# The gates' stage dissolved into the first stage and into attention, and attention's steps put in another order

### What does this kernel compute?

```python
# B, S, NH, DH = 16, 256, 16, 32; q = layernorm(x), k = v = context
x_in = concatenate([q, k, v], axis=-1)
ig, fg = x_in @ Wi + bi, x_in @ Wf + bf              # the gates: one number per token and head
log_f_cum = cumsum(log_sigmoid(fg))                  # over the 256 tokens
log_D = where(lower_triangle, log_f_cum[s] - log_f_cum[t] + ig[t], -inf)
max_log_D = max(log_D, over t)
D = exp(log_D - max_log_D)
C = (q k^T / sqrt(DH)) * D
Cn = C / (maximum(abs(C.sum(-1)), exp(-max_log_D)) + 1e-6)
hn = head_norm(Cn @ v) * ln_scale
x = x + tanh(g_xattn) * hn
x = x + tanh(g_ffn) * mixture(layernorm(x))          # router, 16 experts, shared expert
```

### Which lines change?

The gate stage is gone. Its first half (batches 0 to 7) is computed inside the first stage, whose loop is written out: the operations stand as pieces of a generator between the steps of the last pairs and behind them. The masks are made by GpSimd during the first stage, and their second copies by VectorE and ScalarE instead of by DMA. The second half (batches 8 to 15) is computed in attention's tiles 4 to 13, a piece per tile behind the weighings; for that the first 15 tiles are written out where 3 were. All pieces work on one half, 128 by 256, at a time. In attention, each step now begins with the values of the preceding tile; its queries come behind one piece of decay, and `back` behind the second. The diff is cut to its core.

```diff
-def norm_project_stage(nc, g, d):
+def front_stage(nc, g, d):
...
+            for p in (4, 5):
+                store(sp, p)
+            sp.dma_start(g.kT0[:, :, :], d.ctxT[0].rearrange("(c p) t -> p c t", p=P)).then_inc(g.kT_in[0], 16)
+            sp.dma_start(g.ctx0[:, :, :], d.ctx[0].rearrange("(c p) d -> p c d", p=P)).then_inc(g.ctx_in[0], 16)
+            store(sp, 6)
+            for n, _ in enumerate(gates_saved(sp, gt, half, 0, d)):
+                if n == 1:
+                    store(sp, 7)
+            sp.wait_ge(gt.saved, 16 * 4)
+            sp.wait_ge(masks_ready, 2)
+            load_decay(sp, g, d, 0, 0)
             for k in range(2):
                 sp.wait_ge(stored[k], 32 * PAIRS)
-            sp.wait_ge(later_in, 16 * len(later))
+            sp.wait_ge(later_in, 16 * LATER)
...
+            gates = gates_vector(nc, g, gt, half, 0, ch, ((stored[0], 32 * 4), (stored[1], 32 * 4)))
+            def step(p):
+                if p + 1 < PAIRS:
+                    if p + 1 == PAIRS - 1:
+                        next(gates)
+                        next(gates)
+                    measure(p + 1)
+                norm(p)
+                if p == PAIRS - 2:
+                    next(gates)
+                    next(gates)
+            def drain(p):
+                for _ in range(3):
+                    next(gates)
+                for k in range(2):
+                    n = 2 * p + k
+                    dve.wait_ge(xt_ready, n + 1)
+                    nc.vector.tensor_copy(g.qT_all[:, (n - 2) * DC:(n - 1) * DC, :], psT[k][:, :, :])
+                dve.wait_ge(tanh_ready, 1)
+                nc.vector.tensor_scalar(g.coef[:, :], g.coef[:, :], g.tanh[:, 0:1], None, ALU.mult)
+                for _ in gates:
+                    pass
+                for _ in gates_taken(nc, g, dve, gt, 0, turned_to):
+                    pass
+                second_set(dve, nc.vector.tensor_copy, g.amr[1], maskr)
...
         @block.tensor
         def _(pe):
...
+            run(step, fold)
+            pe.wait_ge(kept, 2 * PAIRS)
+            for _ in gates_tensor(nc, g, pe, gt, half, 0, turned_to):
+                pass
         @block.scalar
...
+            gates = gates_scalar(nc, act, gt, half, 0)
+            def step(p):
+                if 1 <= p < PAIRS - 1:
+                    load_c(p + 1, (p + 1) % 2)
+                copy(p)
+                if p == PAIRS - 1:
+                    next(gates)
+                if p >= 1:
+                    keep(p - 1)
+                    if p - 1 == HB // 2 - 1:
+                        store(act, p - 1)
+                sums(p)
+                if p == 3:
+                    act.wait_ge(later_in, 16 * LATER)
+                    nc.scalar.activation(g.tanh[:, :], g.branch[:, :], ACT.Tanh).then_inc(tanh_ready, 1)
+                    nc.scalar.preload_act_table_set("natural_log_exp_and_others")
+                if p == 5:
+                    next(gates)
+            def drain(p):
+                keep(p)
+                for _ in gates:
+                    pass
+                second_set(act, lambda out, rows: nc.scalar.activation(out, rows, ACT.Copy), g.aml[1], maskl)
+            run(step, drain)
...
+def gates_vector(nc, g, gt, h, k, c, arrived, free=None):
+    dve = c.eng
+    nc.vector.memset(h.ones, 1.0)
+    for sem, count in arrived:
+        dve.wait_ge(sem, count)
+    c.link(nc.vector.tensor_scalar(h.f, h.head[:, 1, :], g.bias[:, 1:2], None, ALU.add))
+    yield
+    if free:
+        dve.wait_ge(*free)
+    nc.vector.scalar_tensor_tensor(out=h.poly, in0=h.f, scalar=-1.0, in1=h.f, op0=ALU.mult,
+                                   op1=ALU.max).then_inc(gt.abs_ready, 1)
+    yield
+    dve.wait_ge(gt.e_ready, 2 * k + 1)
+    yield from log1p_exp(nc, c, h.e, h.lu, h.poly, h.mask, (gt.e_ready, 2 * k + 2))
+    yield
+    c.link(nc.vector.scalar_tensor_tensor(out=h.f, in0=h.f, scalar=0.0, in1=h.lu, op0=ALU.min, op1=ALU.subtract))
+    c.link(nc.vector.tensor_tensor_scan(h.F, h.ones, h.f, 0.0, ALU.mult, ALU.add))
+    yield
+    c.link(nc.vector.scalar_tensor_tensor(out=h.am[:, 0, :], in0=h.head[:, 0, :], scalar=g.bias[:, 0:1],
+                                          in1=h.F, op0=ALU.add, op1=ALU.subtract))
+    c.link(nc.vector.tensor_tensor_scan(h.M, h.am[:, 0, :], h.am[:, 0, :], -3.0e38, ALU.max, ALU.max))
+    yield
+    nc.vector.tensor_scalar(h.am[:, 1, :], h.M, -1.0, None, ALU.mult)
+    nc.vector.tensor_tensor(h.m, h.F, h.M, ALU.add).then_inc(gt.exps_go, 1)
+    yield
+    for q in range(2):
+        dve.wait_ge(gt.part_made, 3 * k + q + 1)
+        nc.vector.tensor_tensor(h.rest, (h.am, h.rest)[q], h.parts[q], ALU.subtract).then_inc(gt.rest_ready, 1)
+        yield
...
+def gates_taken(nc, g, dve, gt, k, turned_to):
+    for n in range(3):
+        dve.wait_ge(gt.ex_turned, 3 * k + n + 1)
+        nc.vector.tensor_copy(g.tmE[:, n, k * P:(k + 1) * P], turned_to[n]).then_inc(gt.tm_taken, 1)
+        yield
...
+def gates_scalar(nc, act, gt, h, k):
+    act.wait_ge(gt.abs_ready, k + 1)
+    nc.scalar.activation(h.e, h.poly, ACT.Exp, scale=-1.0).then_inc(gt.e_ready, 1)
+    act.wait_ge(gt.e_ready, 2 * k + 1)
+    nc.scalar.activation(h.lu, h.e, ACT.Ln, bias=1.0).then_inc(gt.e_ready, 1)
+    yield
+    act.wait_ge(gt.exps_go, k + 1)
+    nc.scalar.activation(h.ex[:, 0, :], h.am[:, 0, 0:P], ACT.Exp, bias=h.am[:, 1, P - 1:P])
+    nc.scalar.activation(h.ex[:, 1, :], h.am[:, 1, P:S], ACT.Exp, bias=h.M[:, P - 1:P])
+    nc.scalar.activation(h.ex[:, 2:4, :].rearrange("p a t -> p (a t)"), h.m, ACT.Exp, scale=-1.0).then_inc(gt.exps, 1)
+    nc.scalar.activation(h.parts[0], h.am, ACT.Copy).then_inc(gt.part_made, 1)
+    yield
+    for q in range(1, 3):
+        act.wait_ge(gt.rest_ready, 2 * k + q)
+        nc.scalar.activation(h.parts[q], h.rest, ACT.Copy).then_inc(gt.part_made, 1)
+        yield
...
+def gates_saved(sp, gt, h, k, d):
+    rows = slice(k * P, (k + 1) * P)
+    sp.wait_ge(gt.exps, k + 1)
+    sp.dma_start(d.em.rearrange("b h t -> (b h) t")[rows], h.ex[:, 1, :]).then_inc(gt.saved, 16)
+    for q in range(3):
+        sp.wait_ge(gt.part_made, 3 * k + q + 1)
+        sp.dma_start(d.am[:, q].rearrange("w b h t -> (b h) w t")[rows], h.parts[q]).then_inc(gt.saved, 16)
+        yield
...
-def gate_stage(nc, g, d):
...
 def attention_stage(nc, g, d, sems):
...
-        R0, RPL, LOOPS = 3, 4, 6
+        R0, RPL, LOOPS = 15, 4, 3
...
+        gt, half = g.gates, gate_half(g.gates, g.gates.main[1])
+        GATES_DVE, GATES_ACT, GATES_ACT_END = (4, 5, 6, 7, 8, 9, 10, 12, 13), (6, 11), (12, 13)
+        GATES_PE = (11, 12, 13)
+        turned_to = [psO[:, 0, 264:264 + P]] * 3
...
+                    sp.wait_ge(q_in[0], 16 * 2)
+                    sp.dma_start(half.head, d.gt.rearrange("w b h t -> (b h) w t")[P:2 * P]).then_inc(gt.head_in, 16)
                 sp.wait_ge(filled, decays_done(2 * b - 1))
-                load_decay(b, 1)
+                load_decay(sp, g, d, b, 1)
+                if b == HB - 1:
+                    for _ in gates_saved(sp, gt, half, 1, d):
+                        pass
...
             def values(i, r, out):
                 b, c = batch(i, r), r % 2
+                pe.wait_ge(c_done, 4 * (4 * i + r + 1))
                 if c == 1:
...
                     pe.wait_ge(o_taken, n)
                 pe.wait_ge(state_taken, batch(i, r) + 1)
+                if r in GATES_PE:
+                    next(gates)
                 for gg in range(4):
...
             def step(i, r, is_last):
                 use = lambda j: uses(i, r, j)
-                queries(i, r)
-                for k in range(2):
-                    ring_free(use(LAST2 + k))
-                    decay(i, r, 2 + k, bank(r, LAST2 + k))
-                    if r % 2 == 1 and k == 0:
-                        gather_state(i, r)
                 if r >= 1:
                     ring_free(use(OUT))
                     values(i, r - 1, bank(r, OUT))
+                for k in range(2):
+                    ring_free(use(last2(r) + k))
+                    decay(i, r, 2 + k, bank(r, last2(r) + k))
+                    if k == 0:
+                        if r % 2 == 1:
+                            gather_state(i, r)
+                        queries(i, r)
+                if r >= 1:
+                    back(i, r - 1, use(OUT))
                 if not is_last:
                     ring_free(use(next2(r)))
                     decay(i, r + 1, 0, bank(r, next2(r)))
-                if r >= 1:
-                    back(i, r - 1, use(OUT))
                 if not is_last:
                     ring_free(use(next2(r) + 1))
                     decay(i, r + 1, 1, bank(r, next2(r) + 1))
...
             def step(i, r, is_last):
                 use = lambda j: uses(i, r, j)
-                for k in range(2):
-                    exps(r, 2 + k, use(LAST2 + k), bank(r, LAST2 + k))
-                    if r % 2 == 1 and k == 0:
-                        keep_state(i, r)
```

(125 more changed lines are left out.)

231 lines of the change are left out of this document (54 added, 177 removed).

### What did one profiled run look like?

How to read it: one execution, slowest core, us unless ns; L and a number is a source line. 1 busy time by engine, 2 the same in 40 slices (tenths; PEclk the granted TensorE clock), 3 DMA queues, 4 the chain that set the end, 5 groups by cost and what they waited for, 6 DMA issues and landing times.

```text
span 788.6 us, 20116 instructions
## 1 busy us (share of the span) xinstructions
PE 685.6 (87%) x7407; PEld 597.4 (76%) x7408; DVE 506.3 (64%) x992; ACT 409.3 (52%) x848; POOL 391.4 (50%) x594
## 2 busy tenths in 40 slices
PE   0785069999999886789999999999999999999994
PEld 0553057777777765678889998999999999999993
DVE  4762846777777787966338787533557666676750
ACT  0766246676666665544454232223556666666662
POOL 2111347888878875632111534132246675757654
PEclk9999579999999999999999999999999999999998
DMA  7982363544545721286761313243678787988854
GB/s 247 297 293 69 138 208 110 182 136 152 157 140 181 236 83 54 84 306 240 265 206 54 108 54 107 55 98 105 190 225 225 233 234 244 232 258 219 254 142 57
DMA packets 90726, 135.66 MB, mean 172 GB/s; under 512 B 16720, under 2 KB 44112, under 8 KB 90672
## 3 DMA queue, kind: packets, MB, share of 16 engines
q1 hardware_dynamic: 74128, 107.41, 41.7%
q0 software_dynamic: 7168, 17.04, 11.0%
q10 hardware_dynamic: 9376, 10.49, 4.2%
HBM read 92.32 MB, written 34.21 MB: 160 GB/s over the span
## 4 chain that ended last, share of the span: by engine, by line
PE 65%; DVE 7%; ACT 5%; DMA 4%; issue 2%; POOL 2%; SPq 0%; POOLq 0%; ACTq 0%; DVEq 0%
PE psH L1229 30%; PE psY L1249 15%; PE psO L702 4%; PE psQ L660 4%; PE ring L645 3%; PE ring L670 2%; ACT dec L744 2%; PE ring L676 2%; PE psT L1209 2%; DMA xT<-over13l 1%; DMA out<-ystage,sidx 1%; ACT state L757 1%; DMA amr<-am 1%; PE psR L1276 1%; DVE xl L1478 1%
## 5 line engine op out<-in xcount | busy, mean ns | idle before, releaser
L1229 PE MATMUL psH<-xh,w13h 128*128 128x256 f32 (+1 forms) x768 | 220.5, 287 | 2.8 <-issue 2.8
L1229 PE MATMUL psH<-xh,w13l 128*128 128x256 f32 (+1 forms) x768 | 215.2, 280 | 0.0
L1229 PE MATMUL psH<-xl,w13h 128*128 128x256 f32 (+1 forms) x768 | 214.9, 280 | 0.0
L1721 POOL TENSOR_TENSOR hl<-sg,hh 128x256 fp32r<-128x256 f32 (+1 forms) x96 | 79.4, 833 | 178.2 <-ACT hh L1352 177.7
L1229 PEld LDWEIGHTS psH<-xh,w13h 128*128 128x128 f32 (+1 forms) x768 | 137.8, 179 | 10.9 <-issue 10.0
L1229 PEld LDWEIGHTS psH<-xl,w13h 128*128 128x128 f32 (+1 forms) x768 | 138.0, 180 | 0.8
L1229 PEld LDWEIGHTS psH<-xh,w13l 128*128 128x128 f32 (+1 forms) x768 | 137.8, 179 | 0.0
L1347 ACT ACTIVATE sg<-psH 128x256 f32<-128x256 f32 (+1 forms) x96 | 36.4, 379 | 126.5 <-PE psH L1229 125.8
L1484 DVE TENSOR_TENSOR sg<-sg,psH 128x256 f32<-128x256 f32 (+1 forms) x96 | 39.9, 416 | 94.2 <-ACT sg L1347 94.2
L744 ACT ACTIVATE dec<-ring 128x512 f32<-128x512 f32 x128 | 74.0, 592 | 26.9 <-PE ring L648 26.2
L821 DVE SCALAR_TENSOR_TENSOR dec<-psQ,dec 128x512 f32<-128x512 f32 x128 | 79.3, 680 | 6.9 <-PE psQ L660 6.2
(11 more groups left out here) (224 smaller groups left out, 1397.5 us busy)
## 6 DMA issues: line engine op xcount, KB each, us to landing
raw<-w13T SPq DMA_DIRECT2D x64, 352.0 KB, 4.4
gcT<-ctxT ACTq DMA_DIRECT2D x8, 1024.0 KB, 5.8
kT<-ctxT SPq DMA_DIRECT2D x16, 512.0 KB, 5.6
ctxs<-ctx SPq DMA_DIRECT2D x16, 512.0 KB, 3.7
xn<-xnorm SPq DMA_DIRECT2D x16, 512.0 KB, 4.0
out<-xres SPq DMA_DIRECT2D x16, 512.0 KB, 4.8
raw<-w2T SPq DMA_DIRECT2D x16, 512.0 KB
qst<-qT_all SPq DMA_DIRECT2D x14, 512.0 KB, 6.4
```

Source lines behind the costliest of these rows:

```text
L1229: last = nc.tensor.matmul(psH[m][0:n, v, :], w[wp][:, c, col:col + n], x[xp][:, c, :], start=(c == 0 and k == 0), stop=(c == DC - 1 and k ...
L1721: nc.gpsimd.tensor_tensor(hs[u.p][1][0:n, m, :], sg[0:n, m, :], hs[u.p][0][0:n, m, :].bitcast(F32), ALU.subtract).then_inc(hl_ready, 1)
```

### How long did it take before?

| | us |
|---|---|
| median of 3 runs | 796.8 (792.76 to 797.93) |
| the profiled execution's own time | 790.37 |
| its span in the profile | 788.6 |
| busy in the span: PE, DVE, ACT, POOL | 685.6, 506.3, 409.3, 391.4 |
| first instruction of the gate stage | 77.71 |
| attention's first decay load issued | 102.32 |

### Did it help?

New time over old: 0.9728, so faster.

| | before | after |
|---|---|---|
| median, us | 794.97 (792.76 to 797.93, 4 runs) | 772.52 (770.56 to 775.68, 4 runs) |
| ratio, 95% interval | | 0.9728 (0.9694 to 0.9762) |
| the profiled execution, its span | 790.37, 788.6 | 775.68, 773.9 |
| attention's first decay load issued | 102.32 | 83.52 |
| first matrix multiplication of attention | 104.59 | 86.11 |

The kernel became 22.5 us faster.

A forecast was written before the change was run, and what follows sets the result against it. The prediction took the gate stage, standing alone with VectorE's chain of dependent small operations and TensorE nearly idle, as the bound. Its terms, -21 + 4 - 2 = -19 us, gave 778 us, range 766 to 789 us.

The forecast's parts named there:

- The main cause: Between first stage and attention: the gate stage of 24.6 us, with TensorE almost idle, and one barrier are removed.
- the front part: Ahead of attention: gate stage removed, first half's tail remains, first decay load issued near 81 us; about 21 us saved.
- the second half of the gates: In attention: about 9 us of VectorE work over ten tiles, charged at 4 us.
- the new order: In attention's steps: values between one tile's weighings and the next tile's queries hide the output copy; 0 to 3 us saved.
- The reason given: In attention's tiles: VectorE's four weighings take 2.48 us of a 6.16 us tile, leaving some room for gate work.
- the ring of weighing, values, queries and weighing: In attention's steps: this chain becomes serial, at about 6 us by estimate, as long as the step before.
- The clock: TensorE's granted clock, 0.50 in the gate stage's slices: 1 us counted as saved.
- The feared way to a slower end: In attention: the serial ring with gate operations inserted stretches all 32 steps by 0.8 us, 26 us, giving 802 us; slower: 0.04.

### Why was the prediction right in its direction and sum, and which terms were mis-sized?

**The main cause.** The forecast was that the kernel gains because the gates no longer have a stage in which TensorE stands still. That is what happened: with the gates spread and attention's steps in their old order the kernel took 777.0 us against 794.75 us, 17.75 us less, out of the 22.65 us that the whole change gained in the same comparison (772.1 us). Attention's first multiplication moved from 104.59 to 86.11 us. The forecast of 778 us lay 5.5 us above the 772.5 us measured, a sum of -19 us where -22.5 us came. That the sum came so near is in part luck: the front part gave some 2.5 us less than was booked, the second half of the gates cost some 2 us less, and these two misses nearly cancel; most of the 3.5 us that are left belong to the new order and to scatter.

**The front part, forecast at -21 us, was 18.5 to 18.8 us.** The first decay load was expected near 81 us and was issued at 83.52 us. The mis-sized step is the tail of the first half's gates: their parts have to wait for ScalarE's last projection copies, which wait 1.71 us for a store; the last part waits another 0.95 us because SyncE is issuing the last pair's stores; and its trip to DRAM takes another 1.9 us before anything can read it. The Trainium skill, page "DMA: Bandwidth & Descriptors", section "Anatomy of one DMA — SWDGE (gpsimd) path", gives a fixed cost of about 2.0 us, beside the time of the bytes, to a transfer issued from GpSimd, most of it the receipt of the write; this one was issued by SyncE, and the trace shows 1.9 us from its issue to the load behind it, bytes included. Up to attention's first queries even less of the lead is left, 105.80 - 89.10 = 16.7 us: what GpSimd sets up for attention began with the old decay load and was hidden behind its 1.85 us in flight, and now begins at 86.07 us, behind the load, with TensorE waiting for it until 88.56 us. The rows of the kernel before, which has no such wait:

```profile
102.32 0.21 POOL L879 MEMSET back_w<- 128x132 f32 x1 [5.49 <-POOLq L373]
...
104.59 0.61 PE L645 MATMUL ring<-amr,aml 128*128 128x128 bf16 x4 [5.25 <-DMA amr<-am]
...
105.80 2.10 PE L660 MATMUL psQ<-qst,kT 32*128 32x128 f32 x32
```

**The second half of the gates in attention, forecast at +4 us, cost about 2 us.** With its operations left out and the transfers kept, the kernel took 770.2 us instead of 772.1, 1.9 us less, with runs that overlap. In the profiles the way from attention's first multiplication to the 25th time that VectorE adds a tile's result to x took 168.4 us without the operations and 171.0 us with them, 2.6 us more, in a stretch that two executions of one kernel repeated to the tenth (168.8 twice before, 171.0 twice after). The reason given, that VectorE has room in a tile, held: in the stretch from 140 to 180 us, which holds such pieces, it is busy 34.3 of 40 us. The work itself was read a little low: the 17.75 us, of which half was to go into attention, are VectorE's from 80 to 100 us, and over the whole stage it is busy 18.56 us. Over attention it waited 32.2 us for ScalarE's squares before, and waits 44.1 us for the queries after. With the old order of steps the same way grew from 168.8 to 173.4 us, but 2.5 of these 4.6 us lie ahead of the first addition (20.8 to 23.3 us), where no piece of the second half has run yet; from there to the 25th it is 2.2 us.

**The new order, booked at 0 to 3 us, was worth 3.5 us alone and 4.9 us with the spread gates.** Each step now begins with the values of the preceding tile, and the queries follow; in the old order the queries came first and the values behind two pieces of decay. The forecast held the ring of weighing, values, queries and weighing to be serial and as long as the step before. In the loop that was right, 24.81 against 24.63 us for four tiles, since TensorE's waits for the output copy and for free banks turned into a wait of 16.5 us for ScalarE's exponentials. What failed is that one step was taken for all tiles: the change also writes out the first 15 tiles, and there the new order is the shorter one. It shows undisturbed in the kernel without the second half's operations. The starts of the queries, first in its written-out tiles, then in its loop:

```profile
125.29 1.17 PE L722 MATMUL psQ<-qst,kT 32*128 32x128 f32 x32
131.03 1.17 PE L722 MATMUL psQ<-qst,kT 32*128 32x128 f32 x32
137.35 1.17 PE L722 MATMUL psQ<-qst,kT 32*128 32x128 f32 x32
...
211.18 1.17 PE L722 MATMUL psQ<-qst,kT 32*128 32x128 f32 x32
217.08 1.17 PE L722 MATMUL psQ<-qst,kT 32*128 32x128 f32 x32
223.56 1.17 PE L722 MATMUL psQ<-qst,kT 32*128 32x128 f32 x32
```

Two tiles take 12.06 us written out and 12.38 us in the loop. The old order does not show this; with the gates spread and the old order, two written-out tiles ahead of the gates' pieces take 12.29 us, as long as in the loop (12.3 us):

```profile
101.12 1.17 PE L716 MATMUL psQ<-qst,kT 32*128 32x128 f32 x32
...
113.41 1.17 PE L716 MATMUL psQ<-qst,kT 32*128 32x128 f32 x32
```

So the new order gains some 0.23 us per two tiles where tiles are written out, by estimate 1.6 us over 14 tiles, and loses 0.09 us in the loop. The kernel with the new order alone writes out only three tiles at the start, and its way to the 25th addition is 0.3 us longer than before. Why the loop's tiles are longer was not tried.

Beside the spread gates, 2.4 us of the new order's gain lie ahead of the 25th addition (173.4 to 171.0), 2.1 of them ahead of the first (23.3 to 21.2 us from the first multiplication). There the granted clock between 90 and 100 us is 0.64 with the old order and 0.88 with the new. The two timelines show the queries of the second tile, the old order first:

```profile
94.16 2.09 PE L716 MATMUL psQ<-qst,kT 32*128 32x128 f32 x32
```

```profile
95.49 1.17 PE L719 MATMUL psQ<-qst,kT 32*128 32x128 f32 x32
```

The same 32 multiplications take 2.09 us at the lower clock level and 1.17 us at the higher. Three profiles with the new order beside the spread gates agree in the 21.2 us; of the old order beside them there is one, so that the clock's later rise belongs to the order is not shown. The rest of the 4.9 us cannot be placed: in the last seven tiles the changed kernel's two profiles stand on either side of the old order's (50.3 and 46.3 against 48.1 us), which is scatter. Where the 3.5 us of the order alone come from is not settled either: up to the 25th addition that kernel is 0.3 us slower, and behind it two executions of the kernel before differ from each other by 6.3 us (the last two parts of their spans, 515.2 and 521.6 us).

**The clock, booked at 1 us of gain,** could not be separated, and in attention's first tiles it went the other way. Before, with TensorE idle in the stage that vanished, it stood at its lower level (1.2 GHz, 0.50 granted) up to 100 us and at 0.60 in the next ten; after the change it is 0.50 between 80 and 90 us, 0.88 in the next ten and 1.00 behind. Worked out from these means, with one rise in each, the lower level lasted for 3.4 us behind attention's first multiplication (104.59 us) before and for 6.3 us (86.11 us) after. The Trainium skill, page "TensorE: Matmul & The Clock Gate", section "What's actually happening", says that the throttled state is the default and that activity releases it; the trace agrees in this stretch, with 0.50 where TensorE is busy for 0.00 us. For the first 20 us of the same profile a table by stretch gives 1.00, with 0.55 us of TensorE work, but the multiplications that begin there are slow, as the first of these rows shows beside the same work later:

```profile
19.45 3.47 PE L272 MATMUL gpsT<-ident,gxn 128*128 128x128 f32 x16 [19.45 <-DVE gxn L240]
27.32 1.97 PE L272 MATMUL gpsT<-ident,gxn 128*128 128x128 f32 x16 [1.89 <-DVE gxn L240]
```

The clock records of this trace begin at 22.58 us, so the 1.00 ahead of that is no measurement.

**The feared way to a slower end,** the ring stretching all 32 steps by 0.8 us, did not occur: in the loop a step grew by 0.045 us (0.18 us over four tiles), and the tiles that hold the gates' operations cost 2.6 us together.

### What carries over to other kernels?

A stage in which one engine works through a chain of small dependent operations costs its whole length; cut into pieces and placed where that engine waits anyway, half of this one cost about 2 us. Estimate such a move at its seams and not by the work: the stores that the next stage reads, the buffers that come free last, and the setup that used to hide behind them took back some 8 of the 24.6 us. A new order of steps should be looked at in its first tiles too, and in written-out tiles and the loop apart: here it left the loop's step as it was and shortened the written-out tiles.

### What did the runs show of the hardware?

A wait of TensorE of one to one and a half microseconds was followed by a clock that fell, or not. Near the end of attention a decay load that took 1.85 us at the start is in flight for 8.04 and 8.85 us in the two profiles of the kernel before and for 7.50 and 6.59 us in those of the changed one; the DMA engines move 263 to 359 GB/s in the slices of 5 us from 265 to 280 us in the two profiles of the kernel before. The timeline of the second profile of the kernel before:

```profile
274.52 1.08 PE L676 MATMUL ring<-dec,vals 128*32 128x128 f32 x32
277.12 0.38 PE L645 MATMUL ring<-amr,aml 128*128 128x128 bf16 x4 [1.52 <-DMA amr<-am]
277.44 0.18 PE L648 MATMUL ring<-corner,identb 32*128 32x24 bf16 x1
277.55 1.99 PE L702 MATMUL psO<-back_w,outT 128*128 128x132 f32 x8
```

```profile
268.14 8.85 DMA amr<-am
```

The second fence is the chain of waits of the same profile. Behind a wait of 1.52 us the eight multiplications of `back` take 1.99 us, where they take 1.17 us elsewhere. The first profile of the kernel before has the same wait with 1.06 us and a granted clock of 1.00 behind it; the changed kernel had it with 1.15 us, up to 261.59 us, and a clock of 0.81 from 260 to 265 us, and in its second profile with 0.24 us and no fall; with the spread gates alone it was 1.44 us, and the clock stayed at 1.00. So the length of this wait does not settle whether the clock falls. The Trainium skill, page "TensorE: Matmul & The Clock Gate", section "What's actually happening", says that the same kernel shows different numbers of slow multiplications in different runs; these profiles agree.

Behind the 25th addition to x, the span's last 10 us left out, the clock stood at its lower level for 3.4 and 17.1 us in the two profiles of the kernel before, and that part took 515.2 and 521.6 us; in those of the changed kernel it was 10.2 and 0.0 us, and 516.8 and 513.2 us. By estimate that is 0.35 to 0.46 us for each us at the lower level. Over all profiles it is not strict: in the kernel without the second half's operations 13.7 us stood beside 515.0 us. It is one reason why a single pair of profiles showed 14.7 us here and the timed runs 22.5 us. That it is the only one was not tried.
